# P times V and the normalisation of O, one unit later

## The diff under test

`LAG` goes from 4 to 5, so P times V of each unit stands one step later on TensorE. The normalisation goes from steps 4 and 12 of a batch to steps 5 and 13 on VectorE, and the high part of O, its low part and its transposition each go one step later on ScalarE, GpSimd and the DMA queue. The output product keeps its steps (`WO_AT`), and the number of buffers of `pt` and of P's two parts stays four.

```diff
-O_HI_AT = (13, 21)
-O_LO_AT = (14, 22)
-TURN_O_AT = (15, 23)
+O_HI_AT = (14, 22)
+O_LO_AT = (15, 23)
+TURN_O_AT = (16, 24)
 WO_AT = (18, 26)
...
-LAG = 4
+LAG = 5
...
-                if s % 8 == 4 and 0 <= (s - 12) // 8 < B * TB:
-                    normalise((s - 12) // 8)
+                if s % 8 == 5 and 0 <= (s - 13) // 8 < B * TB:
+                    normalise((s - 13) // 8)
```

## What the kernel has to compute

```python
q1 = split_heads(x1 @ Wq1, N1)
k = jnp.concatenate([k1, k2], axis=1)      # 256 + 256 keys
v = jnp.concatenate([v1, v2], axis=1)
sim = jnp.einsum('bihd,bjhd->bhij', q1, k) * scale
attn = jax.nn.softmax(sim, axis=-1)
out = jnp.einsum('bhij,bjhd->bihd', attn, v)
return out.reshape(B, N1, h * d) @ Wo + bo
...
x = x + xattn(layernorm(x), ctx)
x = x + shared_ffn(layernorm(x)) + top_1_expert_ffn(layernorm(x))
```

## Baseline

| what | value |
| --- | --- |
| median of three runs | 868.78 us |
| the profiled execution, its span | 870.99 us, 869.3 us |
| VectorE busy | 692.3 us (80%) |
| TensorE busy | 689.0 us (79%) |
| ScalarE busy | 575.4 us (66%) |
| GpSimd busy | 573.2 us (66%) |
| TensorE idle before P times V, all causes | 57.5 us, 47.7 of it for the transposed P |
| TensorE waiting for the normalisation before P times V | 7.2 us |
| chain that ended last, by engine | GpSimd 27%, VectorE 20%, TensorE 17%, issue 10%, DMA 10%, SyncE 10% |
| one batch in the steady state (maximum of step 7 in the chain, 382.08 to 423.86 us) | 41.78 us |

### One profiled run, no edit

One profiled execution on the slowest core, in us unless ns is written; L12 is line 12 of the kernel. 1 busy time (PEld: TensorE's weight loads), 2 busy tenths in 40 slices (PEclk: granted clock), 3 DMA queues, 4 the chain that ended last, 5 costly groups with the idle time before them and its releaser, 6 DMA issues.

```text
span 869.3 us, 22036 instructions
## 1 busy us (share of the span) xinstructions
PE 689.0 (79%) x7664; PEld 478.6 (55%) x7664; DVE 692.3 (80%) x1334; ACT 575.4 (66%) x1252; POOL 573.2 (66%) x590
## 2 busy tenths in 40 slices
PE   0688879888989898979888888879897655388874
PEld 0445646555756566656656565656565433266552
DVE  2677978798989899898989898989897732478774
ACT  1488787777878787878787777677876612144442
POOL 2056676969688888879696969596979844133333
PEclk9999998998999898999998989898998765599998
DMA  7179979898998989897979997979898741366652
GB/s 241 43 196 189 185 137 179 141 188 150 178 169 152 182 153 184 152 184 144 185 141 190 145 184 145 178 136 195 149 164 151 140 86 37 77 142 148 148 146 45
DMA packets 390772, 132.08 MB, mean 152 GB/s; under 512 B 364665, under 2 KB 382982, under 8 KB 390664
## 3 DMA queue, kind: packets, MB, share of 16 engines
q1 hardware_dynamic: 386232, 117.96, 74.1%
q0 software_dynamic: 4432, 12.72, 4.7%
HBM read 26.26 MB, written 15.76 MB: 48 GB/s over the span
## 4 chain that ended last, share of the span: by engine, by line
POOL 27%; DVE 20%; PE 17%; issue 10%; DMA 10%; SPq 10%; ACT 5%; DVEq 0%; ACTq 0%; POOLq 0%
POOL p_hl L505 13%; DMA pt<-p_hl 7%; PE FB L308 7%; SPq L446 5%; DVE neg_max L806 4%; POOL g_hl L519 3%; PE S L1145 2%; POOL h L501 2%; POOL h L499 2%; PE O L308 2%; DVE gate L884 2%; SPq L448 2%; SPq L444 2%; POOL o_hl L510 2%; DVE tern L935 2%
## 5 line engine op out<-in xcount | busy, mean ns | idle before, releaser
L505 POOL TENSOR_TENSOR p_hl<-probs,p_hl 128x512 f16<-128x512 f32 x256 | 306.8, 1204 | 129.6 <-ACT p_hl L661 127.6
L654 ACT ACTIVATE probs<-S,neg_max 128x512 f32<-128x512 f32 x256 | 174.4, 681 | 45.9 <-POOL p_hl L505 23.3
L308 PE MATMUL O<-v_hl,pt 128*128 128x64 f16 x3072 | 134.1, 197 | 57.5 <-DMA pt<-p_hl 47.7
L661 ACT ACTIVATE p_hl<-probs 128x512 f16<-128x512 f32 x256 | 159.8, 624 | 21.7 <-DMA pt<-p_hl 21.5
L806 DVE TENSOR_REDUCE neg_max<-S 128x2 f32<-128x1024 f32 x128 | 155.6, 1216 | 20.6 <-PE S L1145 20.2
L308 PEld LDWEIGHTS O<-v_hl,pt 128*128 128x128 f16 x3072 | 123.1, 101 | 83.8 <-DMA pt<-p_hl 36.6
L308 PE MATMUL FB<-xt,w_hl 128*128 128x256 f16 x768 | 116.2, 303 | 18.5 <-DVE v_hl L802 6.2
L1145 PE MATMUL S<-k_hl,q_hl 64*128 64x512 f16 x768 | 113.0, 403 | 2.1 <-DVE v_hl L802 2.0
L308 PEld LDWEIGHTS FB<-xt,w_hl 128*128 128x128 f16 x768 | 75.4, 108 | 53.2 <-issue 15.4
L575 POOL DMA_INDIRECT out<-x_in,slot_idx x39 | 37.9, 971 | 79.1 <-DVE x_in L1047 77.7
L727 ACT ACTIVATE gate<-probs 128x512 f32<-128x512 f32 x39 | 24.6, 631 | 70.3 <-DVE probs L1024 70.3
(11 more groups left out here) (176 smaller groups left out, 1555.4 us busy)
## 6 DMA issues: line engine op xcount, KB each, us to landing
w_raw<-in_L_ffn_expert_w SPq DMA_DIRECT2D x16, 512.0 KB, 4.6
k_hl<-rows SPq DMA_DIRECT2D x39, 132.0 KB, 2.3
x_in<-in_x SPq DMA_DIRECT2D x16, 256.0 KB, 3.0
c_in<-in_ctx SPq DMA_DIRECT2D x16, 256.0 KB, 3.4
pt<-p_hl SPq DMA_TRANSPOSE x256, 3.6
rows<-rec SPq DMA_DIRECT2D x1, 2080.0 KB, 10.9
w_raw<-in_L_ffn_shared_w SPq DMA_DIRECT2D x2, 512.0 KB, 6.4
k_hl<-rows SPq DMA_TRANSPOSE x39, 3.0
```

The source lines that it names most:

```text
L308: last = nc.tensor.matmul(o, l, r, start=(start and n == 0), stop=(n == len(terms_) - 1))
L505: g.tensor_tensor(p_hl[u % 4][:, 1, :], probs[u % 3][:, :], p_hl[u % 4][:, 0, :], ALU.subtract)\
L654: a_(probs[u % 3][:, :], S2[u // 2 % 2][:, u % 2, :], ACT.Exp, bias=neg_max[:, u // 2 % 4, u % 2:u % 2 + 1], accum_out=sums[:, u % 32:u % ...
L661: a_(p_hl[u % 4][:, 0, :], probs[u % 3][:, :], ACT.Copy).then_inc(p_hi_ready, 1)
```

## On the chip

New time over old: 1.0322, so slower.

The changed kernel takes 898.12 us (median of 4 runs, 895.86 to 900.58) against 870.40 us for the kernel before on the same chip: ratio 1.0322, 95% interval 1.0276 to 1.0368. The profiled execution of the changed kernel took 895.86 us, its span is 894.1 us, 24.8 us more than the span before. Ratios leave out slow executions; there were two, 884.24 and 885.58 us of the seven runs of the first experiment, and they count in its median only.

A forecast was written before the change was run, and what follows sets the result against it. Bound by a chain changing engines once per batch, GpSimd then VectorE, TensorE not on it; 0.9 to 2.3 us lost a batch, likeliest 1.2, times 16 is 19 us, giving 888 us, range 866 to 908.

The forecast's parts named there:

- the hand-over: O's one PSUM bank: the next half's P times V waits for the normalisation, now in units 5 and 13.
- the wait for the transposed P: TensorE at 416.69: the 1.81 us wait goes, bringing nothing alone since TensorE is not on the chain there.
- the strongest way to a faster kernel: Wait at 416.69 delays later scores more than shown, high parts queue less: 0.7 us a batch, 858 us; faster 0.20.
- the first P times V of unit 13: TensorE: starts near 400.1 instead of 397.10, behind the later normalisation; scores at 412.54 come about 2.2 us later.
- the maximum of unit 5: VectorE: moves from 414.08 to about 415.6, ending near 416.8, as its scores come later.
- the 2.88 us in which VectorE stood idle: Idle issue right behind the delayed maximum on VectorE, in which part of the 1.4 us delay vanishes.
- the normalisation behind the logits: VectorE: the other normalisation moves from before the maximum, off the chain, to behind the logits, on it: 0.9 us.
- the sum: All terms together per batch: 0.9 to 2.3 us lost, likeliest 1.2, times 16: 19 us.
- the delay out of unit 13: VectorE's maximum ends 1.4 us after its stretch of the chain began; part vanishes in 2.88 us of idle issue.
- The term for unit 5: The normalisation behind the logits on VectorE's chain adds 0.9 us a batch.

The follow-up runs named there:

- the first experiment: Changed kernel, but TensorE does the first P times V of each eight units with the second, one step later; 879.37 us, ratio 1.004 to the kernel before.

## Afterwards

### Why the prediction was right in its direction, and where its size was off

The main cause of the measured outcome is the hand-over of O's single PSUM bank: last P times V of eight, normalisation on VectorE, first P times V of the next eight. One unit later it falls where TensorE has nothing else to do and where VectorE does other things first. TensorE's wait for it went from 7.2 to 80.9 us, and it holds back the scores: VectorE's wait for them ahead of its maxima went from 20.2 to 63.0 us. Letting VectorE normalise right after the maximum, with all else of the change kept, brought the kernel from 898.1 to 863.4 us; giving TensorE other work during the wait brought it to a ratio of 1.004 (0.998 to 1.010) to the kernel before.

The prediction was 888 us, 866 to 908, with a chance of 0.65 of slower; measured were 898.1 us. It had the hand-over and its direction right; one premise failed and one term was too small. Point by point, for the batch that it read (times counted from the last statistics operation of unit 11 on VectorE, 395.86 us in the trace before, 405.76 us after) and in the mean of the 14 steady batches (105.91 to 685.65 us before, 106.22 to 708.22 us after):

- That the wait for the transposed P goes and brings nothing by itself, as TensorE is not on the chain: it went, from 47.7 to 5.9 us, but the premise, read from one batch, fails in ten of the 14. Between 60 and 760 us the chain of the kernel before passes 11 times from a transposed P to the P times V that waits for it, as at 295.08 in the fence below this list. In the changed kernel it does so once. The prediction had named this as the strongest way to a faster kernel. With VectorE normalising first the kernel is 0.9% faster than before (0.9907, 0.9876 to 0.9939), of which the shorter wait for P is a likely source; its mean granted clock is higher as well (0.931, before 0.912), and no run isolated either.
- That the first P times V of unit 13 comes 3.0 us later: in this batch 2.5 us (1.24 us after that operation before, 3.73 after).
- That the maximum of unit 5 comes 1.5 us later: in this batch 1.2 us (18.22 and 19.39), in the mean 2.4 us (18.96 and 21.33).
- That part of this vanishes in the 2.88 us in which VectorE stood idle in its operations on the clamped logits: in this batch the idle time only shrank to 2.67 us and its end comes 0.7 us later. In the mean the operations with that idle time shrank from 2.4 to 1.0 us, and their end comes 0.9 us later.
- That the normalisation behind the logits adds 0.9 us to VectorE's chain: it did, in this batch (the operation behind it starts 1.65 us later) and in the mean (1.8 us later).
- That the sum is 0.9 to 2.3 us a batch, likeliest 1.2: it was 1.6 in the mean (41.4 to 43.0 us a batch), 2.0 in this one. The mis-sized term is the delay out of unit 13. The likeliest sum left 0.3 us of it behind that idle time; 0.9 us were left in the mean, as the maximum of unit 5 came 2.4 us later and not 1.5. The prediction took TensorE's work behind that wait at its times in the kernel before; in nine of the 14 batches the product that makes V of the context ran wholly or partly at the lower clock (1.2 GHz), and these products took 57.1 us in all, before 46.8. That this makes the difference is argued, not isolated. The term for unit 5 had its size, though TensorE waits there as well, 32.6 us in all. 1.2 times 16 gave 19 us, measured were 27.7.
- That way to a faster kernel, 0.7 us a batch gained, needs a short wait for the normalisation. With VectorE normalising first the batch took 40.9 us against 41.4, a gain of 0.5.

The chain of the kernel before, where a transposed P holds it (start us, us, what):

```profile
290.40 4.63 DMA pt<-p_hl
295.03 0.05 issue
295.08 0.82 PE O L308 x12
295.90 1.40 PE S L1145 x6
```

A gain from the transposed P would have made the sum lower, the whole delay out of unit 13 higher. These two pull against each other, so that the forecast came within about 10 us is in part luck.

What the prediction had not thought of was how little lay between this result and a faster kernel: the step of VectorE was right, its order inside the step was not. Putting the normalisation back by a step instead gave 901.4 us, and VectorE then waited 56.8 us for the last P times V. And moving the normalisation alone, without P times V, gave 917.8 us with a wait of 110.3 us on TensorE.

The Trainium skill, page "PSUM — Partial Sum Buffer", section "PSUM bank collisions raise a hardware error", has it that a TensorE write and a VectorE read of one bank and quadrant (a quarter of the partitions) at one time collide even in disjoint columns. By that rule the wait can't be thinned by letting TensorE write other columns of O while VectorE reads. No run here shows that.

### What to carry to other kernels

When a producer and a consumer share one buffer, count the whole loop (last write, read, next write), and ask for each engine what else stands in its list between its two ends. A shift by one step moves both ends onto other neighbours: TensorE lost the work that had hidden the wait, and VectorE got work ahead of the operation for which TensorE waits. Where a shift disappoints, try the order inside the step before undoing it: here that alone was worth 35 us, more than the change cost.

### What was not expected of the hardware

Two tiny VectorE operations stand in a row, the clamped logits of 128 x 8, and take between 0.21 and 3.05 us each. In unit 5 of the changed kernel's batch above the second was held from 427.33 to 429.99 us. GpSimd's timeline of that stretch:

```profile
426.74 1.00 POOL L541 DMA_INDIRECT rows<-rec,dest  x1 [0.17 <-issue]
427.76 2.27 POOL L505 TENSOR_TENSOR p_hl<-probs,p_hl 128x512 f16<-128x512 f32 x2
430.40 1.15 POOL L505 TENSOR_TENSOR p_hl<-probs,p_hl 128x512 f16<-128x512 f32 x1 [0.36 <-ACT p_hl L661]
```

It got through as GpSimd's back-to-back operations ended (427.76 + 2.27 = 430.03 us), and not between any two of them. The Trainium skill, page "SBUF — State Buffer", section "SBUF: two separate sides", says that a VectorE instruction with two SBUF inputs and a GpSimd instruction that reads SBUF share ports as an exclusive lock, and that whichever starts first has them for the whole instruction while the other is blocked. This row agrees, with 2.67 us of hold. No run here took GpSimd's work away, so the cause is read from the times and not shown. How long the hold is differs between the kernels: the operations on the clamped logits took 34.0 us in 14 batches of the kernel before, 13.5 us in the changed one and 12.8 us with VectorE normalising first.
